# Experts' end: the last block normalised in two halves, the last two blocks stored by SyncE and ACT, and no clearing of semaphores behind the second program

### What is the reference?

```python
scores = softmax(mean(x, axis=1) @ Wg.T)
sel = top_k(scores, 1)                      # one expert for each image
h = gelu(einsum('bth,ehf->betf', x, W1) + b1)
y = einsum('betf,efh->beth', h, W2) + b2
out = einsum('beth,be->bth', y, scores * one_hot(sel, 3))
return layernorm(x + out)                   # over the 192 channels
```

### Which lines change?

The last block's four pairs are treated as two halves: the variances of pairs 0 and 1 get EPS as soon as they are there, GpSimd takes their root, and VectorE writes them before it begins with pair 3; pairs 2 and 3 follow. The stores of the last two blocks are issued by SyncE (the first image of each pair) and ACT (the second), eight each; GpSimd issues none of them. SyncE and ACT each wait for their own eight stores, GpSimd for those of the blocks ahead. The call of `clear` behind the second program is gone; the one between the two programs stays.

```diff
@@ -1473,6 +1473,7 @@
         hid = [m.ps(banks, f"hid{i}", [P, TILE]) for i in range(HB)]
         acc = [m.ps(banks, f"acc{i}", [P, TILE]) for i in range(BLK)]
     s_id, s_half, s_end = m.sem("ident"), m.sem("half"), m.sem("last_rows_stored")
+    s_enda = m.sem("last_rows_stored_by_act")
     s_x = m.sems("x_loaded", UN)
     s_w1, s_w2 = m.sems("w1_loaded", 2), m.sems("w2_loaded", 2)
     s_dup, s_tr, s_xh, s_xl = m.sem("x_dup"), m.sem("transposed"), m.sem("x_hi"), m.sem("x_lo")
@@ -1497,6 +1498,10 @@
     def ended(b):
         return isinstance(b, int) and b == NB
 
+    def pairs(b):
+
+        return (slice(0, BLK // 2), slice(BLK // 2, BLK)) if ended(b) else (slice(0, BLK),)
+
     def started(b):
         return not (isinstance(b, int) and b == 0)
 
@@ -1552,9 +1557,10 @@
             load_image(sp, 0, 0, s)
         blocks(sp, body)
 
-        for j in range(BLK):
-            store_image(sp, NB - 1, (NB - 1) % 2, j, 1, s_end)
-        sp.wait_ge(s_end, 16 * BLK)
+        for p in (NB - 2, NB - 1):
+            for j in range(BLK):
+                store_image(sp, p, p % 2, j, 0, s_end)
+        sp.wait_ge(s_end, 16 * 2 * BLK)
 
     def gpsimd(pool):
         listed(pool)
@@ -1566,16 +1572,18 @@
             if not started(b):
                 return
             p, u = b - 1, (r - 1) % 2
-            pool.wait_ge(s_ve, p + 1)
-            nc.gpsimd.tensor_tensor(rstd[:], ve[:], half[:], ALU.pow).then_inc(s_rt, 1)
-            for j in range(BLK):
-                for i in range(1 if ended(b) else 2):
-                    store_image(pool, p, u, j, i, s_st[u])
+            for k, at in enumerate(pairs(b)):
+                pool.wait_ge(s_ve, p + 1 + k)
+                nc.gpsimd.tensor_tensor(rstd[:, at], ve[:, at], half[:, at], ALU.pow).then_inc(s_rt, 1)
+            if not final(b):
+                for j in range(BLK):
+                    for i in range(2):
+                        store_image(pool, p, u, j, i, s_st[u])
 
         blocks(pool, body)
         for u in range(2):
 
-            pool.wait_ge(s_st[u], 16 * (GRP * NB // 2 - (BLK if u == (NB - 1) % 2 else 0)))
+            pool.wait_ge(s_st[u], 16 * GRP * (NB - 2) // 2)
 
     def scalar(act):
         def duplicate(b, r):
@@ -1621,6 +1629,10 @@
         duplicate(0, 0)
         ready(0, 0)
         blocks(act, body)
+        for p in (NB - 2, NB - 1):
+            for j in range(BLK):
+                store_image(act, p, p % 2, j, 1, s_enda)
+        act.wait_ge(s_enda, 16 * 2 * BLK)
 
     def vector(dve):
         def ready(b, r):
@@ -1635,9 +1647,25 @@
             u = r % 2
             nc.vector.tensor_copy(wc[:], weights[:, bass.ds(BLK * b, BLK)]).then_inc(s_wc, 1)
             dve.wait_ge(s_wc, b + 1)
+            last = isinstance(b, int) and b == NB - 1
+            parts = pairs(NB if last else b)
+
+            def variance(k, at):
+                dve.wait_ge(s_ag, BLK * b + at.stop)
+                nc.vector.tensor_scalar(ve[:, at], mv[:, at, 1], EPS, None, ALU.add).then_inc(s_ve, 1)
+
+            def write(k, at):
+                dve.wait_ge(s_rt, b + 1 + k)
+                need(dve, s_st[u], 8 * GRP * (b - u))
+                for j in range(at.start, at.stop):
+                    nc.vector.tensor_scalar(out[:, u, j], yb[:, j], mv[:, j, 0:1], rstd[:, j:j + 1], ALU.subtract,
+                                            ALU.mult).then_inc(s_o, 1)
+
             for j in range(BLK):
                 k = BLK * b + j
                 c = k + 1
+                if last and j == BLK - 1:
+                    write(0, parts[0])
                 dve.wait_ge(s_acc, c)
                 nc.vector.tensor_tensor(yc[:], acc[j][:, D:2 * D], w2[:, u, 2 * NC * D:].bitcast(F32), ALU.add).then_inc(s_yc, 1)
                 dve.wait_ge(s_yc, c)
@@ -1650,13 +1678,10 @@
                 dve.wait_ge(s_bs, c)
                 nc.vector.memset(mark[:], 0.0)
                 nc.vector.bn_aggr(mv[:, j], st[:]).then_inc(s_ag, 1)
-            dve.wait_ge(s_ag, BLK * b + BLK)
-            nc.vector.tensor_scalar(ve[:], mv[:, :, 1], EPS, None, ALU.add).then_inc(s_ve, 1)
-            dve.wait_ge(s_rt, b + 1)
-            need(dve, s_st[u], 8 * GRP * (b - u))
-            for j in range(BLK):
-                nc.vector.tensor_scalar(out[:, u, j], yb[:, j], mv[:, j, 0:1], rstd[:, j:j + 1], ALU.subtract,
-                                        ALU.mult).then_inc(s_o, 1)
+                if last and j == BLK // 2 - 1:
+                    variance(0, parts[0])
+            variance(len(parts) - 1, parts[-1])
+            write(len(parts) - 1, parts[-1])
 
         def body(b, r):
             u = r % 2
@@ -1914,7 +1939,6 @@
             route.tensor(pe)
             moe.tensor(pe)
 
-    clear(second_half)
     return ["x0", "y", "x2", "x3", "h", "out"] if debug else ["out"]
 
 
```

### What does the profiler show before the change?

How to read it: one execution, slowest core, us unless ns; L and a number is a source line. 1 busy time by engine, 2 the same in 40 slices (tenths; PEclk the granted TensorE clock), 3 DMA queues, 4 the chain that set the end, 5 groups by cost and what they waited for, 6 DMA issues and landing times.

```text
span 1052.0 us, 22110 instructions
## 1 busy us (share of the span) xinstructions
PE 889.2 (85%) x7162; PEld 774.5 (74%) x7162; DVE 683.3 (65%) x1587; ACT 547.3 (52%) x910; POOL 379.3 (36%) x398
## 2 busy tenths in 40 slices
PE   4896999994999999738999948999999628999980
PEld 4896788873887888626888837999998617888870
DVE  3999655551666676615666625888888724888882
ACT  3342433344787888704443446777776307655620
POOL 2343100014455556500212143676667400333332
PEclk9899899997999999958999989999999859999995
DMA  7364577445546654215566564455553026666721
GB/s 280 150 240 155 186 267 268 164 154 145 137 121 172 170 157 122 66 69 184 200 249 232 193 195 103 108 137 147 141 144 94 28 93 248 226 219 249 260 75 27
DMA packets 113610, 172.85 MB, mean 164 GB/s; under 512 B 61952, under 2 KB 71744, under 8 KB 108544
## 3 DMA queue, kind: packets, MB, share of 16 engines
q1 hardware_dynamic: 92288, 119.75, 36.0%
q0 software_dynamic: 11328, 33.11, 9.0%
q10 hardware_dynamic: 9920, 19.07, 5.9%
HBM read 94.21 MB, written 40.85 MB: 128 GB/s over the span
## 4 chain that ended last, share of the span: by engine, by line
PE 27%; issue 14%; POOL 4%; ACT 3%; POOLq 2%; DVE 2%; SPq 1%; DMA 1%; DVEq 0%; ACTq 0%
PE at_po L1283 3%; POOL out L1516 2%; PE ff_acc L629 2%; PE ff_acc L631 2%; PE ff_acc L630 2%; POOLq L1504 2%; PE at_pt L1263 1%; PE at_sc L1217 1%; PE ff_hid L85 1%; PE ff_hid L89 1%; PE ff_hid L88 1%; PE ff_hid L86 1%; PE ff_hid L87 1%; SPq L820 1%; POOL mo_rstd L1570 1%
## 5 line engine op out<-in xcount | busy, mean ns | idle before, releaser
L942 POOL TENSOR_TENSOR at_el<-at_ee,at_eh 128x768 f16<-128x768 f32 x64 | 105.5, 1649 | 152.7 <-ACT at_eh L1034 83.7
L562 ACT ACTIVATE ff_g<-ff_hid,ff_bias 128x512 f32<-128x512 f32 x96 | 66.1, 689 | 140.1 <-PE ff_hid L89 140.1
L601 DVE CAST ff_gh<-ff_g 128x512 fp32r<-128x512 f32 x96 | 55.4, 577 | 87.2 <-ACT ff_g L562 86.8
L1114 DVE TENSOR_REDUCE at_mx<-at_sc 128x12 fp32r<-128x768 f32 x64 | 61.3, 957 | 38.4 <-PE at_sc L1219 36.9
L1217 PE MATMUL at_sc<-all_kb,all_q 128*128 128x256 f32 x192 | 60.6, 316 | 28.1 <-DMA all_q<-at_ks 21.1
L1283 PE MATMUL at_po<-all_vb,at_et 128*128 128x68 bf16 x1920 | 71.9, 195 | 13.1 <-DVE at_ot L1122 7.1
L1283 PEld LDWEIGHTS at_po<-all_vb,at_et 128*128 128x128 f16 x1920 | 64.9, 98 | 23.3 <-issue 20.2
L629 PE MATMUL ff_acc<-ff_gh,ff_wh 128*128 128x512 f32 x192 | 74.9, 390 | 0.8 <-DVE ff_gl L603 0.8
L923 POOL TENSOR_TENSOR all_vb<-at_vt,at_one 64x576 bf16<-64x576 bf16 x64 | 73.0, 1141 | 5.0 <-ACT at_vt L997 2.5
L631 PE MATMUL ff_acc<-ff_gl,ff_wh 128*128 128x512 f32 x192 | 74.8, 389 | 0.0
L630 PE MATMUL ff_acc<-ff_gh,ff_wl 128*128 128x512 f32 x192 | 74.7, 389 | 0.0
(11 more groups left out here) (271 smaller groups left out, 2846.1 us busy)
## 6 DMA issues: line engine op xcount, KB each, us to landing
mo_w<-expert_first SPq DMA_DIRECT2D x10, 1539.0 KB, 6.2
mo_w<-expert_second SPq DMA_DIRECT2D x10, 1248.0 KB, 8.4
pe_raw<-patches SPq DMA_DIRECT2D x8, 1536.0 KB, 6.5
ff_x<-x SPq DMA_DIRECT2D x16, 768.0 KB, 6.0
all_kb<-at_ks SPq DMA_DIRECT2D x368, 32.0 KB, 2.1
all_q<-at_ks SPq DMA_DIRECT2D x92, 128.0 KB, 3.1
at_res<-x ACTq DMA_DIRECT2D x12, 768.0 KB, 8.5
x<-pe_out POOLq DMA_DIRECT2D x8, 768.0 KB, 3.9
```

The lines of the kernel that those rows point to most:

```text
L562: nc.scalar.activation(g[:, n % HB], hid[n % HB][:], ACT.Gelu_apprx_tanh, bias=bias[:, f:f + 1]).then_inc(s_g, 1)
L942: nc.gpsimd.tensor_tensor(el[:, j % 2], ee[:, j % 2], eh[:, j % 2], ALU.subtract).then_inc(s_el, 1)
```

### What were the times without the change?

| what | us |
|---|---|
| time, median of 3 (range) | 1056.09 (1053.04 to 1058.47) |
| the profiled execution: its time, its span | 1053.59, 1052.0 |
| VectorE on one pair of the last block, start to start of the first step | 1.7 |
| VectorE, writing of the four pairs of a block | 1.25 |
| one store to landing at the end, median | 1.9 |
| GpSimd, last store of the third block from the end, start | 1018.26 |
| busy share of the span: TensorE, VectorE, ACT, GpSimd | 85%, 65%, 52%, 36% |

### Did it help?

Faster: a run takes 0.72% less time than it did.

| what | before | after |
|---|---|---|
| time, median of 7 (range), us | 1054.92 (1053.04 to 1060.71) | 1049.81 (1044.93 to 1052.24) |
| ratio after to before, 95% interval | | 0.9928 [0.9899, 0.9958] |
| the profiled execution: its time, its span, us | 1053.59, 1052.0 | 1051.48, 1049.8 |
| experts' stage begins (GpSimd's memset of `half`), us | 852.32 | 860.12 |
| VectorE begins the last block (its copy of `weights`), us | 1023.19 | 1031.28 |

A forecast was written before the change was run, and what follows sets the result against it. The prediction took GpSimd's serial work and its 10.36 us end drain as the bound. Earlier stores 3, drain 10.4 and clearing 1.55 us, less 0.5, were summed to 14.3 us off: 1042 us, range 1039 to 1049.

The forecast's parts named there:

- What bounds the end: End of the program: GpSimd's serial work, then its 10.36 us DRAIN, set the time; nothing is left for TensorE there.
- The drain goes away: GpSimd's drain at the program's end: read as work left over from recent stores, so the whole 10.4 us goes.
- The branch that came close: End drain fixed at 10.36 us, begun when GpSimd is done near 1033.1: saving 8 us, 1048 us; no chance given.
- The sum for 1042 us: Whole kernel: 3 + 10.4 + 1.55 given as 15, less 0.5 for added steps and barrier, 14.3 us off.
- 3 us by earlier stores: Last block: the last store of SyncE and ACT lands at 1036.8, near 1039.7 before, saving 3 us.
- The halves: Last block: one more small variance and root, in the 0.5 us for added steps and barrier; first half written about 1029.6.
- The clearing: Clearing of semaphores at the program's end, from 1050.4 to 1051.9: removed, saving 1.55 us.
- the 0.5% that the forecast named: Whole kernel: faster by over 0.5% had chance 0.94, within 0.5% 0.05, slower 0.01.

### Why was the prediction right in direction and wrong in its largest term?

The main cause of the outcome is that GpSimd no longer issues the last stores, so that the drain which ends the program on GpSimd starts some 8 us earlier, 8.9 us behind VectorE's first step on the last block and not 16.6. From that step to the end the kernel takes 18.5 us and took 28.8. Of these 10.3 us, 7.7 come from the earlier start of the drain, 0.9 from its being shorter, and 1.5 from the clearing that is gone. With the stores alone given back to GpSimd it took 29.6 us, and nothing of the gain was left. Of these, 2.4 us are a wait that the halves add when GpSimd stores; without it 27.2 would remain, 8.7 more than with the stores moved, which are the 7.7 and the 0.9.

- **What bounds the end: right for the kernel before.** The forecast named GpSimd's serial work and then its 10.36 us drain. Both stood on the path before, and both still do after, where the forecast of 1042 us had the stores end last.
- **The drain goes away: wrong, and the term that failed.** It was read as work left over from the latest stores, so that all 10.4 us would vanish once GpSimd's last store was old. It takes 9.4 us behind GpSimd's last work although that store is 14 us old. What it takes grows with the number of DMAs that GpSimd has issued since its last drain: drains behind 4, 8, 12 and 50 landed DMAs took 0.37, 0.70, 1.02 and 4.15 us, one behind nothing 0.03, one behind 24 list reads 0.05. Twelve stores fewer are 0.98 us by that, and 0.9 was measured. And with one drain added ahead of the experts' stage, long before any of the stores at the end, the last one fell to 5.5 us. The forecast compared the drains at the ends of the first and of the second program, 5.32 and 10.36 us, and took the age of the stores for the cause. They stood behind 34 and 126 DMAs of GpSimd. The number accounts for the 10.36 us, but only for 2.8 of the 5.32, which began with a transfer of 768 KB in flight; the rest stays open. So does a run with 48 tiny DMAs more: 162 should have cost 13.3 us by the number, and the drain took 9.3.
- **The branch that came close, and luck in it.** A drain of unchanged length that starts when GpSimd is done gave 1048 us; by the ratio the kernel takes 0.9928 x 1056.09 = 1048.5. The mechanism of that branch is the right one. Its number is closer than its terms: it had GpSimd done 9.9 us behind VectorE's first step, 8.9 was measured, and the drain 0.9 us too long. It thus saved 8 us where the trace shows 10.3, and the ratio's 7.6 comes with the scatter of the code ahead. The upper bound of 1049 us held by half a microsecond. The sum for 1042 us has a slip of its own: its terms give 14.45 us off and not 14.3, which changes nothing.
- **3 us by earlier stores: near in size, but off the path.** All stores have landed 12.9 us behind VectorE's first step on the last block, and 16.7 us before the change, so 3.8 us earlier; the forecast's 1036.8 is 13.6 behind that step. Since the drain ends 5.4 us later than the stores, their landing is not what counts. Only with two drains added, which left 0.1 us of the last one exposed, did the stores end the program, 13.3 us behind that step, 15.5 us less than before: what was forecast for a drain that costs nothing was 14.3.
- **The halves.** The forecast charged 0.5 us for them and the barrier and let the earlier first half stand in the 3 us. With the last block in one piece the stretch is 18.4 us against 18.5: they bring nothing. The drain even ended 0.5 us sooner without them, in one execution. With the stores on GpSimd they cost more: VectorE waited 4.0 us for the first half's power, which stood behind eight stores. They do make the stores land about 2 us earlier, which would count only where the stores end last; no run with two drains left them out.
- **The clearing: right.** It took 1.55 us in the trace before and is gone, and nothing came back outside of the span: time less span was 1.6 us before and 1.6 to 1.7 in the seven executions of after. The Trainium skill, Runtime: NRT & Kernel Launch, section on the preamble/postamble breakdown, lists a reset of semaphores by the runtime behind the kernel. No trace here shows that reset; that the difference did not grow agrees with it.
- **The size.** The stretch at the end gained 10.3 us, the ratio says 7.6 with an interval of 4.4 to 10.7, or 0.4% to 1.0%: a gain is shown, but not that it is over the 0.5% that the forecast named. The profiled executions reach the experts' stage between 852.3 and 860.1 us in six kernels that share all the code ahead but for one drain of GpSimd's, and that scatter lies on top.

### What carries over to other kernels?

Look for drains in the queues at the end of a program before counting the work: an engine that is idle in the profile may still hold up the barrier, and the drain of GpSimd cost about 0.082 us for each DMA that it issued since its last one, for 4 to 126 DMAs and with the two exceptions told above. What moves the end is to finish GpSimd's own work early, to issue fewer DMAs there, or to drain in an idle stretch: one added drain ahead of the experts' stage shortened the end by 4.0 us, two by 5.3. And where all the code ahead scatters by 8 us, measure a change at the end from an event near it.

### What did the runs show of the hardware?

GpSimd's DRAIN took 34 ns behind nothing and 82 to 84 ns more for each DMA, alike for 16 bytes and for 48 KB and whether they had landed just before it or 11 us earlier; 46 ns behind 8 small operations. At 64, 114 and 126 DMAs the last drain was within 0.05 us of that count. SyncE's took 7 ns at the end of the changed kernel, behind 391 DMAs since its drain before, all landed, and 0.37 us at the end of the first program, where it began right behind an issue. The Trainium skill, DMA: Bandwidth & Descriptors, section SWDGE vs HWDGE vs iDMA, says that for DMAs issued from GpSimd a core of GpSimd computes the descriptors in software, and that those of SyncE and ACT are made by hardware. That a cost for each DMA shows on GpSimd alone agrees with it, 9.4 us behind 114 DMAs against 7 ns behind 391; what the drain does with each DMA no run here shows. The row of a drain can begin while GpSimd's work ahead of it still runs, so its cost is read from the end of that work: the row of a drain added ahead of the experts' stage is 4.73 us long, but from the end of the last issue it took 4.16, as against 4.15 us for the same 50 DMAs long landed. That a 96 KB transfer was still in flight made no difference there. The drain at the end of the first program, with one of 768 KB in flight, took 1.8 us more than the count says; why, no run here shows.
